# Block 2's integer product moved from the end of the first cross attention into the head of the gated stage, and that head in another order

### Which function is being tuned?

```python
def _layernorm(x, axis=-1, eps=1e-05):
    m = jnp.mean(x, axis=axis, keepdims=True)
    v = jnp.var(x, axis=axis, keepdims=True)
    return (x - m) / jnp.sqrt(v + eps)

x = x + L0_attn(_layernorm(x)); x = x + L0_xattn(_layernorm(x), ctx_1024)
x = x + L0_ffn(_layernorm(x)); x = x + L1_attn(_layernorm(x))
x = x + L1_xattn(_layernorm(x), ctx_1024, mask); x = x + L1_ffn(_layernorm(x))

def L0_ffn(lhs):                       # rhs: 256 x 256
    lhs_scale = jnp.maximum(jnp.max(jnp.abs(lhs), axis=2, keepdims=True), 1e-12) / 127.0
    rhs_scale = jnp.maximum(jnp.max(jnp.abs(rhs), axis=0, keepdims=True), 1e-12) / 127.0
    q_lhs = jnp.clip(jnp.round(lhs / lhs_scale), -127, 127)
    q_rhs = jnp.clip(jnp.round(rhs / rhs_scale), -127, 127)
    return (q_lhs @ q_rhs) * lhs_scale * rhs_scale

def L1_attn(x):                        # 4 heads, key width 64, value width 128
    q, k, v = x @ Wq * 64 ** -0.5, x @ Wk, x @ Wv
    g = jax.nn.log_sigmoid(x @ gk_w1 @ gk_w2 + gk_b) / 16.0
    # per head: S = exp(g)[:, None] * S + k[:, None] * v[None, :];  o = q @ S
    o = o * jax.lax.rsqrt(jnp.mean(o * o, axis=-1, keepdims=True) + 1e-5) * rms_w
    return (o * jax.nn.silu(x @ Wg)) @ Wo
```

### What was edited?

The steps of block 2's integer product after its quantisation (Iq, iq, Jq, jq, sq, rq) leave the lists of the first cross attention and stand in those of the gated stage's head. N of block 2 there waits for rq of block 2. The lists of TensorE, VectorE and ScalarE in the head are rewritten as a whole. The transposed integers lie in part of the last block's gate buffer and no longer in the buffer of xn. GpSimd's scaling of the output weights waits for the first z. `moments_of` and `rstd_of` are the two old helpers for the last block, with the block and the count as arguments.

```diff
@@ -203,24 +203,33 @@
     return nc.scalar.activation(rstd, rstd, ACT.Exp, scale=-0.5)
 
 
+def moments_of(nc, R, dve, own, made, i, count):
+
+    for s in range(SUB):
+        ins = nc.vector.bn_stats(R.st[:, 6 * s:6 * s + 6], R.x[:, tokens(i, s)])
+    ins.then_inc(own, 1)
+    dve.wait_ge(own, count)
+    for s in range(SUB):
+        ins = nc.vector.bn_aggr(R.mv[:, 2 * (i * SUB + s):2 * (i * SUB + s) + 2], R.st[:, 6 * s:6 * s + 6])
+    ins.then_inc(made, 1)
+    dve.wait_ge(made, count)
+
+
+def rstd_of(nc, R, act, made, logs, rstd_made, i, count):
+    rstd = R.rstd[:, i * SUB:(i + 1) * SUB]
+    act.wait_ge(made, count)
+    nc.scalar.activation(rstd, variances(R, i, i + 1), ACT.Ln, bias=R.eps[:, 0:1]).then_inc(logs, 1)
+    act.wait_ge(logs, count)
+    nc.scalar.activation(rstd, rstd, ACT.Exp, scale=-0.5).then_inc(rstd_made, 1)
+
+
 def last_moments(nc, R, dve, own, made):
 
-    for s in range(SUB):
-        ins = nc.vector.bn_stats(R.st[:, 6 * s:6 * s + 6], R.x[:, tokens(NB - 1, s)])
-    ins.then_inc(own, 1)
-    dve.wait_ge(own, 1)
-    for s in range(SUB):
-        ins = nc.vector.bn_aggr(R.mv[:, 2 * ((NB - 1) * SUB + s):2 * ((NB - 1) * SUB + s) + 2], R.st[:, 6 * s:6 * s + 6])
-    ins.then_inc(made, 1)
-    dve.wait_ge(made, 1)
+    moments_of(nc, R, dve, own, made, NB - 1, 1)
 
 
 def last_rstd(nc, R, act, made, logs, rstd_made):
-    rstd = R.rstd[:, (NB - 1) * SUB:NB * SUB]
-    act.wait_ge(made, 1)
-    nc.scalar.activation(rstd, variances(R, NB - 1, NB), ACT.Ln, bias=R.eps[:, 0:1]).then_inc(logs, 1)
-    act.wait_ge(logs, 1)
-    nc.scalar.activation(rstd, rstd, ACT.Exp, scale=-0.5).then_inc(rstd_made, 1)
+    rstd_of(nc, R, act, made, logs, rstd_made, NB - 1, 1)
 
 
 def quantise(nc, R, dve, chain, n, part, floor, before, signal):
@@ -878,9 +887,9 @@
 
 
 XA_ADDED = {
-    "PE": {("T", 1, 7): "I0", ("T", 2, 7): "J0 I1", ("W", 2, 7): "J1 I2", ("O", 3, 6): "J2"},
-    "ACT": {("r", 0, 0): "a0", ("r", 1, 2): "a1", ("T", 1, 7): "I0", ("T", 2, 7): "I1", ("N", 0, 7): "I2 R0 R1 R2"},
-    "DVE": {("N", 0, 6): "J0 s0", ("N", 0, 7): "J1 s1", ("O", 3, 6): "J2 s2"},
+    "PE": {("T", 1, 7): "I0", ("T", 2, 7): "J0 I1", ("W", 2, 7): "J1"},
+    "ACT": {("r", 0, 0): "a0", ("r", 1, 2): "a1", ("T", 1, 7): "I0", ("T", 2, 7): "I1", ("N", 0, 7): "R0 R1"},
+    "DVE": {("N", 0, 6): "J0 s0", ("N", 0, 7): "J1 s1"},
 }
 
 
@@ -1273,9 +1282,9 @@
 
 
 GLA_HEAD = {
-    "PE": "Xb0 Xa0 Xa1 Xb1 F0 Xa2 Xb2 H0 L0 F1 Iq3 H1 L1 H2 H3 Jq3 H4 F2 H5 Mq0 H6 H7 H8 L2 H9 H10 Xb3 Xa3 H11 F3 L3 H12 H13 H14 H15",
-    "DVE": "N0 p0 N1 yq3 N2 zq3 z0 y0 jq3 sq3 z1 y1 N3 g0 g1 mq0 z2 y2 z3 y3 g2 g3",
-    "ACT": "xb0 xa0 p0 xa1 xa2 xb1 f0 f1 xb2 iq3 h0 h1 h2 n0 n1 l0 l1 rq3 h3 h4 f2 h5 h6 h7 h8 h9 h10 xb3 xa3 h11 f3 n2 l2 n3 l3 h12 h13 h14 h15",
+    "PE": "Iq2 Xb0 Xa0 Jq2 H0 Xa1 F0 H1 Xb1 H2 H3 H4 F1 L0 Iq3 Mq0 H5 L1 Jq3 Xa2 H6 Xb2 H7 F2 H8 H9 H10 Xb3 Xa3 L2 H11 F3 L3 H12 H13 H14 H15",
+    "DVE": "N0 N1 p0 jq2 sq2 yq3 zq3 N2 z0 mq0 y0 z1 y1 jq3 sq3 g0 N3 z2 y2 g1 z3 y3 g2 g3",
+    "ACT": "iq2 xb0 xa0 p0 h0 xa1 h1 rq2 xb1 f0 h2 h3 h4 f1 iq3 h5 n0 xa2 xb2 l0 n1 l1 f2 rq3 h6 h7 h8 h9 xb3 h10 xa3 h11 f3 n2 l2 n3 l3 h12 h13 h14 h15",
 }
 GLA_BODY = {
     "PE": "T5 O3 U3 V1 S2 Q1 W6 E2 G0",
@@ -1352,7 +1361,7 @@
         sst, osq = [xn[1][:, c * D:(c + 1) * D] for c in range(2)], xn[1][:, 512:1024]
         ss, rr = two("ss", GH), two("rr", GH)
 
-        i_xt, i_sc = og[0].bitcast(BF16), gate[NB - 1]
+        i_xt, i_sc = gate[NB - 1][:, SUB * D:SUB * D + 512].bitcast(BF16), gate[NB - 1]
 
         ot = [z[1][:, c * 512:(c + 1) * 512] for c in range(2)]
         ps = ctx.enter_context(nc.psum_tensor("gla_ps", [P, 8, 512], F32))
@@ -1433,7 +1442,7 @@
                 elif st == "p":
                     last_moments(nc, R, dve, late_own, late_made)
                 elif st == "N":
-                    if n == NB - 1:
+                    if n > 1:
                         behind(dve, "rq", n)
                     behind(dve, "Xa", n - 2)
                     behind(dve, "Xb", n - 2)
@@ -1444,10 +1453,12 @@
                     quantise(nc, R, dve, quant, n, 0 if st == "yq" else 1, 1e-12, 0, quantised)
                 elif st == "jq":
                     behind(dve, "Jq", n)
-                    integer_product(nc, R, dve, n, ps, bank["Jq", n], i_sc, i_own, 1, i_done)
+                    behind(dve, "jq", n - 1)
+                    integer_product(nc, R, dve, n, ps, bank["Jq", n], i_sc, i_own, n - 1, i_done)
                 elif st == "sq":
                     behind(dve, "jq", n)
-                    last_moments(nc, R, dve, i_moments_own, i_moments)
+                    behind(dve, "sq", n - 1)
+                    moments_of(nc, R, dve, i_moments_own, i_moments, n, n - 1)
                 elif st == "mq":
                     behind(dve, "Mq", 0)
                     means.link(nc.vector.tensor_scalar(R.wm[:, :], ps[:, bank["Mq", 0], 0:2], 1.0 / (FH * D), 1e-5, ALU.mult, ALU.max))
@@ -1521,6 +1532,7 @@
 
         @block.gpsimd
         def _(pool):
+            pool.wait_ge(z_ready, 1)
             nc.gpsimd.tensor_scalar(W["gWo"][:, :], W["gWo"][:, :], W["rms_w"][:, 0:1], None, ALU.mult).then_inc(wo_ready, 1)
 
         @block.tensor
@@ -1698,9 +1710,10 @@
                     block_rstd(nc, R, act, logs_ready, n)
                 elif st == "iq":
                     behind(act, "Iq", n)
+                    behind(act, "Jq", n - 1)
                     nc.scalar.activation(i_xt, ps[:, bank["Iq", n], :].bitcast(BF16), ACT.Copy).then_inc(i_saved, 1)
                 elif st == "rq":
-                    last_rstd(nc, R, act, i_moments, i_logs, i_rstd)
+                    rstd_of(nc, R, act, i_moments, i_logs, i_rstd, n, n - 1)
 
 
 
```

### What does the profiler show before the change?

One profiled execution on the slowest core, in us unless ns is written; L12 is line 12 of the kernel. 1 busy time (PEld: TensorE's weight loads), 2 busy tenths in 40 slices (PEclk: granted clock), 3 DMA queues, 4 the chain that ended last, 5 costly groups with the idle time before them and its releaser, 6 DMA issues. The chain is left out here.

```text
span 924.7 us, 18868 instructions
## 1 busy us (share of the span) xinstructions
PE 829.3 (90%) x6842; PEld 520.3 (56%) x6842; DVE 662.3 (72%) x2303; ACT 396.8 (43%) x776; POOL 51.3 (6%) x56
## 2 busy tenths in 40 slices
PE   2889997997799999994799999997999998889995
PEld 2656775885344544553357777785435344345664
DVE  6777865346886878878445546566887799789994
ACT  1444443322043535442574333432244454346777
POOL 1231221000000000001000000004000000000000
PEclk8999999999699999997899999998999999999999
DMA  9600002000000000000000000000000000000001
GB/s 325 231 2 2 2 3 92 1 0 1 1 2 1 2 1 2 2 1 1 0 1 2 1 2 1 1 1 1 1 2 1 1 1 2 1 1 1 23 25 46
DMA packets 11947, 18.21 MB, mean 20 GB/s; under 512 B 2640, under 2 KB 8400, under 8 KB 11472
## 3 DMA queue, kind: packets, MB, share of 16 engines
q1 hardware_dynamic: 11856, 17.00, 5.2%
HBM read 14.90 MB, written 2.10 MB: 18 GB/s over the span
## 5 line engine op out<-in xcount | busy, mean ns | idle before, releaser
L1248 ACT ACTIVATE xa_w<-xa_ps 103x1024 f32<-103x1024 f32 (+1 forms) x96 | 92.5, 1021 | 81.6 <-PE xa_ps L1186 62.9
L1155 PE MATMUL xa_ps<-xa_kb,xa_qt 32*128 32x308 f32 x512 | 77.5, 478 | 9.8 <-DVE xa_mx L1011 5.0
L1011 DVE CUSTOM_DVE_ANT_0 xa_junk<-xa_ps,xa_far 128x154 bf16<-128x154 f32 x256 | 63.7, 316 | 16.1 <-PE xa_ps L1155 16.0
L998 DVE TENSOR_SCALAR xa_pen<-xa_ps 128x616 bf16<-128x616 f32 x64 | 50.9, 795 | 25.6 <-PE xa_ps L1155 25.5
L1011 DVE CUSTOM_DVE_ANT_0 xa_junk<-xa_ps,xa_pen 128x154 bf16<-128x154 f32 x256 | 66.1, 313 | 2.2
L1170 PE MATMUL xa_ps<-xa_qt,xa_kb 32*103 32x512 f32 (+1 forms) x384 | 57.0, 622 | 4.3 <-ACT xa_w L1248 2.7
L1155 PEld LDWEIGHTS xa_ps<-xa_kb,xa_qt 32*128 32x128 f32 x512 | 33.2, 188 | 45.6 <-issue 39.0
L1200 PE MATMUL xa_ps<-xa_w,xa_vb 103*32 103x512 f32 (+1 forms) x384 | 50.6, 596 | 0.4
L1916 PE MATMUL bn_ps<-bn_hs,diag 128*128 128x512 f32 x96 | 47.8, 611 | 3.3 <-DVE bn_hs L1842 3.3
L1200 PE MATMUL xa_ps<-xa_w,w_den_rows 103*32 103x512 f32 (+1 forms) x384 | 50.2, 592 | 0.0
L1011 DVE DVE_READ_ACCUMULATOR2_ANT xa_mx<- 128x1 f32 x512 | 43.1, 84 | 0.0
(11 more groups left out here) (293 smaller groups left out, 1731.3 us busy)
## 6 DMA issues: line engine op xcount, KB each, us to landing
x_res<-in_x SPq DMA_DIRECT2D x4, 512.0 KB, 5.5
w_bw<-in_bw SPq DMA_DIRECT2D x2, 1024.0 KB, 5.8
out_x<-x_res SPq DMA_DIRECT2D x4, 512.0 KB, 3.2
w_w<-in_w SPq DMA_DIRECT2D x2, 512.0 KB, 6.3
w_decay<-in_decay SPq DMA_DIRECT2D x1, 1024.0 KB, 8.2
w_ctx<-in_ctx SPq DMA_DIRECT2D x1, 616.0 KB, 9.4
w_x_wq<-in_x_wq SPq DMA_DIRECT2D x2, 256.0 KB, 8.1
w_x_wk<-in_x_wk SPq DMA_DIRECT2D x2, 256.0 KB, 8.0
```

What stands on the lines that cost most here:

```text
L998: nc.vector.tensor_scalar(pen[u % 3][:, m * 2 * PAIR:(m + 1) * 2 * PAIR].rearrange("p (g k) -> p g k", g=2), ps[:, at:at + 2, 0:PAIR], 0.0 ...
L1011: ins = nc.vector.tensor_tensor_reduce(junk[:, at * CTX:(at + 1) * CTX], ps[:, bank("M", m, u) + h // 2, off:off + CTX], mask, 1.0, -3e38, ...
L1155: ins = nc.tensor.matmul(ps[:, bank(st, n, u) + g, 0:PAIR], qt[i % 2][r, kk * BLK + s * P:kk * BLK + (s + 1) * P], kb[b][kk][r, :], start= ...
L1248: nc.scalar.activation(w[(u * 3 + n) % 5][0:MT[n], h * 2 * BLK:(h + 1) * 2 * BLK].rearrange("p (g n) -> p g n", g=2), ps[0:MT[n], at:at + ...
```

### How long did it take before?

| what | us |
|---|---|
| median of 3 runs | 927.25 |
| lowest and highest run | 926.93, 929.24 |
| the profiled execution's own time | 926.48 |
| its span in the profile | 924.7 |
| TensorE busy | 829.3 (90%) |
| VectorE busy | 662.3 (72%) |
| ScalarE busy | 396.8 (43%) |
| GpSimd busy | 51.3 (6%) |

### What did the forecast say?

TensorE has the most work but is kept waiting by VectorE; 5.3 + 0.7 + 7.9 - 1.7 - 1.4 = 10.8 us saved gives 916.5 us, between 912.8 and 920.5.

### What happened to the run time?

Faster: a run takes 1.7% less time than it did.

| kernel | median, us | lowest to highest |
|---|---|---|
| before, 4 runs | 927.52 | 926.93 to 929.24 |
| after, 4 runs | 912.09 | 911.48 to 912.90 |

The ratio after to before is 0.9825, with a 95% interval of 0.9807 to 0.9844: 15.4 us saved where 10.8 were forecast. The executions in the two profiles differ by 13.6 us of span (924.7 and 911.1), because the one of after is the slowest of its four runs and the one of before lay at the fast end; the medians are the better measure of the size.

A forecast was written before the change was run, and what follows sets the result against it.

The forecast's parts named there:

- The meeting of the stages: Between cross attention and gated stage: with block 2's product gone, the first normalise starts about 5.3 us earlier.
- The wait of 6.12 us for z of block 1: In the gated stage's head: TensorE waited for z behind block 3's integer product on VectorE; the new order puts z ahead.
- the 7.9 us in the sum: In the head: about 7.9 us saved from the 6.12 us wait for z and 1.8 us of slow matmuls after it.
- The first normalise: At the gated stage's start: 2.10 us beside GpSimd's weight scaling, a later one 1.38; moving the scaling saves 0.7 us.
- a term of 1.4 us: In the head: cost of new short waits around block 2's product and N2, and a slower start of TensorE, 1.4 us.
- block 2's own steps: On TensorE in the head: block 2's transposes and product cost about 1.7 us, estimated from block 3's same steps.
- slow matmuls: In the head after the wait for z: four matmuls took 3.78 us where others take 1.98; 1.8 us to save.
- The two table loads more on ScalarE: On ScalarE: two more table loads of 1.28 us, where there is slack.
- The gain is held to the end: Behind the head: the 10.8 us saved are kept to the end, since the body there is limited by TensorE.
- the way to a slower kernel that the prediction named: In the head: block 2's longer chain and table loads delay gate products over 14 us, about 931 us; slower 0.03.

### Why the prediction had the direction and most of the mechanism, and the size too small

The kernel went from 927.5 to 912.1 us because TensorE, which has the most work in the head of the gated stage, hardly waits there any more, and because that head starts earlier. Counted from the start of the first normalise, TensorE stood still for 11.75 us before (2.16 until its first matmul, then 1.18, 1.47, 0.33, 6.12 and 0.49) and for 0.92 us after (0.43 and 0.49). The head, from that normalise to the first product with the prefix matrix, shrank by 11.4 us, from 55.26 to 43.90, and its start moved 5.5 us closer to the last residual add of the cross attention.

- The meeting of the stages was right: 5.3 us were forecast for the product's leaving the cross attention, and 5.46 were measured (from the add to the first normalise, 6.98 to 1.52 us). What the prediction did not see is that this is worth something only with the new order. With the product moved and the old order kept the kernel took 927.6 us, as before: the head grew by 5.6 us, since the normalise of block 2 now waits for block 2's own product and every gate product stood behind it, and TensorE waited 7.60 us for it. With three gate products put ahead of it there, the wait was 2.26 us, the head 5.4 us shorter and the time 923.5 us. Under the new order the move was worth about 5 us: with the new order and the product left where it was, the kernel took 917.1 us.
- The wait of 6.12 us for z of block 1 (the sum that the gate's decays are made from), which stood behind block 3's product on VectorE, was read rightly and is gone. As a cost by itself it was smaller than the 7.9 us in the sum: with only that swap made in the kernel before, the head was 4.35 us shorter and the time by its interval 0.7 to 4.2 us, because a wait of 1.20 us for a gate copy took part of its place and in that run the first gate product of the head took 3.59 us in place of 1.88, at a granted clock of 0.51.
- The first normalise was 0.7 us shorter, as forecast. On the time this does not show: with GpSimd's scaling put back at the start of the stage the changed kernel took 912.4 us, and its head was 0.48 us longer.
- The step that failed is the size of the head: 0.7 + 7.9 - 1.7 - 1.4 = 5.5 us were forecast, 11.4 measured. The 0.7 us for a first normalise without GpSimd beside it came (TensorE's transposes of block 0 start 1.43 us after it in place of 2.16). The rest, 4.8 us by the forecast, was 10.6: from those transposes to the first prefix product 53.10 us became 42.47. Only one wait was counted as saved there, and a term of 1.4 us was set aside for new ones. But TensorE's idle time in that stretch fell from 9.59 to 0.49 us: the 1.18 and 1.47 us for the normalises of blocks 1 and 2 and the 0.33 us for a copy went too, and no new wait came but one of 0.43 us ahead of it.
- The other two terms of the head were nearer. For block 2's own steps 1.7 us were set against the gain (block 3's take 0.62 and 1.04 us before). The transposes (1.01 us, at 417.03) run while VectorE makes the first normalise and TensorE would stand still; the product was paid, with 1.92 us at 420.23. For slow matmuls 1.8 us were counted as saved; TensorE was busy for 43.51 us of the stretch before and for 41.98 after, with that product in it, so that its other work took about 3.4 us less. The granted clock was 0.88 in the stretch before and 0.94 after.
- With the new order alone and the product where it was, the order and the later scaling were worth 10.5 us, with a head 10.9 us shorter; the prediction's terms for them, 0.7 + 7.9 - 1.4, come to 7.2.
- The two table loads more on ScalarE were rightly taken to be off the path: seven loads stand in the head up to 458.81 us, where five stood up to 476.13 before, and TensorE waits for ScalarE 0.49 us in all.
- The gain is held to the end, as was said, up to the clock. From the first product with the prefix matrix to the end the two profiled executions took 446.4 us before and 450.2 after with nearly the same waits of TensorE, whose 3013 matmuls were busy for 415.6 and 420.1 us. The granted clock differs in some stretches. This length did not go with the change: the profiled executions of the other five kernels, with the product in either place, took 446.4 to 450.9 us from there. Of the 16.8 us gained by then, and 0.5 ahead of the add, the two spans show 13.6. One of the stretches with another clock lies in the second cross attention, 80 to 100 us behind its start, first before, then after; the columns are the stretch, the busy time and count of each engine, the granted clock and the DMA's share:

```profile
710.40:730.40 20.00, 19.19 (x190) 7.89 (x188) 17.70 (x67) 11.69 (x15) 0.00 (x0) 1.00 0.01 2
```

```profile
693.04:713.04 20.00, 19.34 (x178) 9.17 (x180) 17.14 (x57) 10.32 (x12) 0.00 (x0) 0.91 0.01 2
```

So the way to a slower kernel that the prediction named, that block 2's longer chain holds up the gate products, is there, though smaller than the 14 us it would have needed: it cost 5.6 us where the order was old. The new order does away with it by giving TensorE gate products of a block that is ready.

### What carries over to other kernels?

In this kernel, work taken out of the end of one stage and put into the head of the next saved nothing by itself, as the next stage's busiest engine stood behind it in the order; it paid where independent work of that engine was listed ahead of the step that the moved work delays. When a reordering is priced, add up all the idle time of the busiest engine in that stretch, from the stage's first instruction on, and ask of each piece what will stand there afterwards. Added work is free only so far as it falls into idle time: here the eight transposes did, and the product behind them did not.

### What did the runs show of the hardware that was not expected?

The slow start of TensorE is not gone with the long pause at the meeting of the stages. In the changed kernel TensorE's records stop for only 2.58 us where the stages meet, and still its first work runs at the lower level (1.2 of 2.4 GHz for most of it):

```profile
417.30:425.20 7.90, 7.47 (x38) 4.98 (x39) 6.98 (x21) 4.48 (x7) 0.00 (x0) 0.60 0.00 1
425.20:440.30 15.10, 15.10 (x98) 7.84 (x93) 13.61 (x31) 11.17 (x18) 2.86 (x1) 1.00 0.01 1
```

The granted clock was 0.60 in the first stretch, and 1.00 in the next. Eight transposes took 1.97 us there and 1.04 later. The Trainium skill, in "TensorE: Matmul & The Clock Gate", section "What's actually happening", says that the throttled level is the default and that activity releases it; the trace agrees in the rise from 0.60 to 1.00.

For one pair of steps, which of VectorE and GpSimd is slowed went with the order of their starts. With GpSimd's scaling begun at 435.82 in the changed kernel and a VectorE step that reads two inputs from the on-chip buffer at 436.03, the VectorE step took 1.99 us in place of 1.22. In the run with the product moved and the old order the same VectorE step began first, at 438.54, and took 1.23, and the scaling, from 438.61, took 3.87 us in place of 2.86. Both came a second time: 1.99 and 2.87 us with the new order alone, 1.23 and 3.87 us with the three gate products ahead. The Trainium skill, in "SBUF — State Buffer", section "Who interferes with whom", says that such a pair shares one port pair and that the one that issues first decides who waits. The trace agrees on that. The section also calls the pair an exclusive lock, but the VectorE step did not wait for the scaling's end: it lost 0.77 us where the scaling ran for 2.65 us more.
